# Engine loops unrolled, scores and maximum halves in turns, and the projections moved from VectorE's PSUM ring to ScalarE's score banks

## The chip, the cores and the metric

The kernel runs on one core of a Trainium2 chip. The metric is the time of one execution in microseconds of device time; where several runs are given, it is their median. PE is TensorE, PEld its weight loads, DVE is VectorE, ACT is ScalarE, POOL is GpSimd and SP the queue that issues the DMAs.

## The reference

```python
x = L0_attn_x                                   # (4, 1024, 128)
x = x + attention(layernorm(x))                 # 16 heads of 8, biases on q, k, v and the output
x = x + ffn(layernorm(x))
# ffn: 6 nodes, each an attention of 8 heads of 16 over outputs of earlier nodes
for c in range(6):
    q = ew[c, 0] * (nodes[in_q] @ We[eq] + be[eq])
    k = ew[c, 1] * (nodes[in_k] @ We[ek] + be[ek])
    v = ew[c, 2] * (nodes[in_v] @ We[ev] + be[ev])
    o = mha(q, k, v, Wq[c], Wk[c], Wv[c], Wo[c])      # softmax over 1024 keys
    nodes[c] = act_w[c] * o + q
out = layernorm(nodes[5]) * ln_g + ln_b
```

The softmax is over all 1024 keys of a batch entry. Everything is float32. The scores are formed from three bfloat16 parts of q and of k, six products of parts stacked along the contraction.

## The kernel before

The work is 32 steps of one shape. Steps 0 to 7 are the first attention, two per batch entry with 8 of the 16 heads each; steps 8 to 31 are the six nodes times four batch entries. A step needs, in this order: the projections k, q1, q and v; the maximum of every row of scores (so that the exponential can be taken of score minus maximum, the maximum going in as three more contraction rows, "mrow"); the scores again, transposed, with their exponentials; the product of the probabilities with v (PV), with a row of ones for the denominators; the output projection.

The kernel is a software pipeline written by hand. Iteration g (from -2 to 32) carries the scores, exponentials and PV of step g (`has_b`), the maxima of step g+1 (`has_max`) and its v, the projections k, q1 and q of step g+2 (`has_proj`), and the output of step g-1 (`has_out`). Odd attention steps end with a "mid" tail in the iteration after (layer norm of the sum), the last four steps with a "last" tail. An iteration has 32 slots n. A slot has four scores of 128 x 512, two tiles of maxima u = 2n and 2n+1 with two halves of 128 x 512 each, and the PV of slot n-2. Slots 1, 2, 4, 6, 11, 15, 17, 20, 28 (`AT_MROW1`, `AT_K`, `AT_Q1`, `AT_Q`, `AT_V`, `AT_OUT`, `AT_T1`, `AT_MROW0`, `AT_T2`) have a "chore" besides.

PSUM is shared so: `sc` has three banks for the scores, filled by PE and emptied by ACT's exponentials (L929), which write `probs`; `ring` has two regions of two banks each, for the maxima and all chores, claimed in the order of `ring_uses`; `acc` is one bank for PV. DVE empties a maximum tile with one reduction over 128 x 1024 (L1231) and the regions of k, q1, q and v with a bias add or copy over 128 x 1024 (L1083, L1077). ACT empties mrow, t1 and t2. `claim` (PE waits until the ring's region is free), `filled` and `evacuated` are the waits on the ring. PE computes q in two stages, q1 = W x_q + b and q = W' q1 + b'; in the attention steps the first weight is the identity, so that q1 is a copy of its input. q1 is also stored to `resid`, from where a node's step adds it back at its output.

In steps 0 to 6 (`paired`) a matmul uses 48 or 51 contraction rows, and heads lie in either half of PE's rows, so that a score and a maximum half of different halves run side by side; the other steps use 96 or 99 rows and four column tiles of 32 (`column_tiles`). PE's order in a slot (its `body`) is score, half, score, half, score, half, score, half where this and the next step are paired (iterations 0 to 5), and two scores, two halves, two scores, two halves elsewhere, with mrow ahead of the first half of the slot and every other chore ahead of the second. `score` waits with a count written out by hand:

```python
before = i - 2 if i >= 3 else (-1, 0, -2)[i]
wait(pe, s["exp_done"], value("scores", g, pair, before))
```

POOL splits k and q into three bfloat16 parts (`split`), which SP stores and loads back in the layout of the scores (`aug_loads`, 24 DMAs of one half). POOL also scales the context by the denominators' reciprocals (`context`), for which the output projection waits.

Iterations 1 to 4 are a loop of two rounds of two iterations, and iterations 9 to 28 one of ten rounds, on every engine (`LOOPS`; SP only has the second). In a loop a wait compares with a register, which an instruction of its own computes. The other iterations are straight code.

Of the kernel before, what the change touches and what calls it, by code (L numbers as in the profile page):

```python
# [25 lines left out]
ALU = mybir.AluOpType  # L26
# [64 lines left out]

def has_out(g):
    return 0 <= g - 1 < STEPS
# [28 lines left out]

def chores(g, n):
# [3 lines left out]
    if n == AT_K and has_proj(g):  # L127
        out.append(("k", 0))
    if n == AT_Q1 and has_proj(g):
        out.append(("q1", 0))  # L130
    if n == AT_Q and has_proj(g):
        out.append(("q", 0))
    if n == AT_V and has_max(g):
        out.append(("v", 0))
# [21 lines left out]
def per_iteration(g):  # L156
    b, m, a, o, t = has_b(g), has_max(g), has_proj(g), has_out(g), tail(g)
    return {
        "scores": 4 * SLOTS * b,
# [35 lines left out]
LOOPS = [(1, 2), (9, 10)]  # L195
# [28 lines left out]
def preln_attention_cell(nc, x, Wq, bq, Wk, bk, Wv, bv, Wo, bo, ew, act_w, We, be, fWq, fWk, fWv, fWo, ln_g, ln_b, out):  # L224
# [24 lines left out]
    with ExitStack() as ctx:  # L249
# [104 lines left out]
        def claim(pe, g, pair, use):  # L354
# [7 lines left out]
            return ring[:, r]  # L362

# [91 lines left out]
        def _(sp):  # L455
# [140 lines left out]
            def body(g, pair):  # L596
# [38 lines left out]
                if has_proj(g):  # L635
                    hold(sp, s["parts_stored"], value("proj", g, pair, 32, 32))
                    if has_b(g):
                        hold(sp, s["scores_ready"], value("scores", g, pair, 64))
                    aug_loads(g, 0)
# [19 lines left out]
                if g < STEPS:  # L659
                    n = g + 1  # L660
                    if has_proj(g):
                        evacuated(sp, g, pair, ("q", 0))
                        hold(sp, s["q1_stored"], value("proj", g, pair, 16, 16))
                    if has_max(g):
                        evacuated(sp, g, pair, ("v", 0))
# [11 lines left out]
                if has_proj(g) and g > G0:  # L677
                    if has_b(g):
                        hold(sp, s["scores_ready"], value("scores", g, pair, 128))
# [24 lines left out]

            for g in range(G0, LOOPS[1][0]):
                body(g, None)
            iterations(sp, body, LOOPS[1][0])
# [6 lines left out]
        def _(pe):  # L714
# [40 lines left out]
            def project(g, pair, use, w, src):  # L755
                region = claim(pe, g, pair, use)
                for half in range(2):
                    last = pe.matmul(region[:, half, :], w, src[:, 512 * half:512 * half + 512], start=True, stop=True)  # L758
                last.then_inc(s["ring_full"], 1)

            def chore(g, pair, use):
                kind, hg = use
                w, src_k, src_q = (w_a, xk, xq) if g > G0 else (st_a[:, 0, :], x_out[1], x_out[1])
                if kind == "k":
                    wait(pe, s["loaded"], value("loads", g + 1, pair))
                    project(g, pair, use, w[:, 2 * D:3 * D], src_k)
                elif kind == "q1":
                    project(g, pair, use, w[:, 0:D], src_q)
                elif kind == "q":
                    evacuated(pe, g, pair, ("q1", 0))  # L770
                    project(g, pair, use, w[:, D:2 * D], q1)
                elif kind == "v":
                    pe.wait_ge(s["loaded"], value("loads", g + 1, pair))
                    region = claim(pe, g, pair, use)
                    for k in range(NB):
                        last = pe.matmul(region[:, k // 4, 128 * (k % 4):128 * (k % 4) + 128],  # L776
                                         xv[:, 128 * k:128 * k + 128], w_v[:, :], start=True, stop=True)
                    last.then_inc(s["ring_full"], 1)
                elif kind == "mrow":
# [25 lines left out]
            def score(g, pair, n, j):  # L805

                i = 4 * n + j
# [448 lines left out]
```

## Time and profile before

| | |
|---|---|
| median of 3 runs | 3278.85 us (3277.76 to 3282.3) |
| the profiled execution | 3271.45 us |
| its span | 3269.7 us |
| mean granted TensorE clock | 0.968 of full speed |
| PE busy | 3080.4 us, 94% |
| DVE busy | 2711.5 us, 83% |
| ACT busy | 2233.4 us, 68% |
| POOL busy | 813.8 us, 25% |
| DMA queues | 39.3% of 16 engines' span, 91 GB/s |

The span is that of the profiled execution, from its first instruction to its last; the execution's own time is 1.75 us more, and the median of the runs 7.4 us more than that. Busy shares are of the span. A window of the trace counts as one iteration when it starts at one iteration's first maximum on DVE and ends at the next one's; it then holds 64 reductions (65 where the cut falls into one).

### The profile page before, as it was taken

The numbers are of one execution on the slowest core, as the hardware profiler recorded it, in microseconds if no ns is written. First come the engines' busy times: TensorE is split into PE (matmuls) and PEld (weight loads), VectorE is DVE, ScalarE is ACT, GpSimd is POOL, SyncE is SP. The second block draws the span as 40 slices with busy tenths as digits, with TensorE's granted clock in tenths as the row PEclk, the third lists the DMA queues.
The fourth block names the chain that finished last, engine by engine and source line by source line (L and its number), as shares of the span: only waits on it lengthen the run. The fifth ranks groups of instructions, "written<-read, shape, count | busy, mean of one in ns | idle before, by whom it ended". The sixth has DMA issues, their size and how long they took to land.

```text
span 3269.7 us, 96897 instructions
## 1 busy us (share of the span) xinstructions
PE 3080.4 (94%) x37357; PEld 1136.6 (35%) x37357; DVE 2711.5 (83%) x2626; ACT 2233.4 (68%) x4306; POOL 813.8 (25%) x698
## 2 busy tenths in 40 slices
PE   4799989999999999999999999999999999999994
PEld 3122222222333334334343443434334333433331
DVE  7889989898888888888888888888888888888841
ACT  0067777776777777767777776767767677777783
POOL 1212212323221222221122222122222112222223
PEclk7589999999999999999999999999999999999997
DMA  6312222343534453434454443545344445444211
GB/s 161 122 46 80 74 82 81 97 104 67 115 85 100 99 111 92 88 88 92 89 111 101 101 81 76 111 89 109 93 83 99 87 92 108 100 101 81 57 30 35
DMA packets 167223, 296.09 MB, mean 91 GB/s; under 512 B 36855, under 2 KB 67211, under 8 KB 166630
## 3 DMA queue, kind: packets, MB, share of 16 engines
q1 hardware_dynamic: 166780, 289.79, 39.3%
q8 instruction: 327, 5.36, 0.8%
q14 instruction: 116, 0.95, 0.1%
HBM read 193.17 MB, written 96.50 MB: 89 GB/s over the span
## 4 chain that ended last, share of the span: by engine, by line
PE 80%; DVE 11%; issue 6%; ACT 2%; POOL 0%; DMA 0%; DVEq 0%; ACTq 0%; POOLq 0%; SPq 0%
PE sc L813 24%; PE acc L844 23%; PE ring L824 22%; DVE mx L1231 9%; PE ring L758 6%; PE ring L776 2%; PE ring L792 2%; ACT probs L929 2%; PE ring L802 0%; ACT ctx_t L945 0%; DVE xhat L1206 0%; DVE q L1083 0%; DVE stats L1185 0%; DMA xt<-rest_t 0%; ACT xtok L907 0%
## 5 line engine op out<-in xcount | busy, mean ns | idle before, releaser
L929 ACT ACTIVATE probs<-sc 128x512 f32<-128x512 f32 x4096 | 2153.7, 602 | 807.0 <-PE sc L813 799.1
L1231 DVE TENSOR_REDUCE mx<-ring 128x1 f32<-128x1024 f32 x2048 | 2420.3, 1218 | 303.3 <-PE ring L824 298.8
L824 PE MATMUL ring<-k_aug,q_aug 96*32 96x512 bf16 (+1 forms) x13696 | 1280.0, 383 | 49.1 <-DVE mx L1231 36.7
L813 PE MATMUL sc<-q_aug,k_aug 99*32 99x512 bf16 (+1 forms) x13696 | 1259.1, 382 | 44.9 <-issue 29.0
L844 PE MATMUL acc<-probs,v_sb 128*32 128x512 f32 x8192 | 1068.8, 596 | 2.8 <-ACT ctx_t L945 1.8
L813 PEld LDWEIGHTS sc<-q_aug,k_aug 99*32 99x32 bf16 (+1 forms) x13696 | 386.6, 95 | 1165.7 <-ACT probs L929 916.6
L824 PEld LDWEIGHTS ring<-k_aug,q_aug 96*32 96x32 bf16 (+1 forms) x13696 | 391.0, 96 | 446.5 <-DVE mx L1231 167.7
L988 POOL TENSOR_TENSOR ctx_t<-ctx_t,rden_b 128x2048 f32<-128x2048 f32 x32 | 146.1, 4566 | 690.2 <-DMA rden_b<-rdens 690.2
L844 PEld LDWEIGHTS acc<-probs,v_sb 128*32 128x32 f32 x8192 | 230.3, 109 | 235.5 <-issue 46.3
L399 POOL CAST msp<-mx 128x32 bf16<-128x32 f32 x64 | 13.4, 209 | 1182.3 <-DVE mx L1231 1182.1
L1083 DVE TENSOR_SCALAR q<-ring,w_a 128x1024 f32<-128x1024 f32 x62 | 79.6, 1284 | 48.1 <-PE ring L758 48.1
L399 POOL CAST ksp<-k 128x1024 bf16<-128x1024 f32 x31 | 32.1, 1036 | 279.3 <-DVE k L1083 279.1
L913 ACT ACTIVATE mrow_sb<-ring 108x256 bf16<-108x256 f32 x64 | 24.5, 383 | 106.1 <-PE ring L784 106.1
L1217 DVE SCALAR_TENSOR_TENSOR node_t<-ring,w_o,res_sb 128x1024 f32<-128x1024 f32 x32 | 41.1, 1285 | 67.1 <-PE ring L792 67.1
L792 PE MATMUL ring<-ctx_t,w_o 128*128 128x512 f32 x128 | 65.0, 631 | 22.2 <-issue 21.6
L945 ACT ACTIVATE ctx_t<-acc 128x512 f32<-128x512 f32 x128 | 76.0, 594 | 1.6 <-PE acc L844 1.6
L990 POOL TENSOR_TENSOR ctx_t<-ctx_t 128x1024 f32<-128x1024 f32 x32 | 75.9, 2372 | 2.5
L406 POOL TENSOR_TENSOR qsp<-rest,qsp 128x1024 bf16<-128x1024 f32 x32 | 69.3, 2167 | 2.6
L401 POOL TENSOR_TENSOR rest<-q,qsp 128x1024 f32<-128x1024 f32 x32 | 68.9, 2153 | 2.6
L758 PE MATMUL ring<-xk,w_a 128*128 128x512 f32 x124 | 64.6, 645 | 2.7 <-DVE mx L1231 2.6
L776 PE MATMUL ring<-w_v,xv 128*128 128x128 f32 x512 | 66.9, 285 | 0.2 <-DVE mx L1231 0.2
L401 POOL TENSOR_TENSOR rest<-k,ksp 128x1024 f32<-128x1024 f32 x31 | 66.4, 2141 | 2.5
(116 smaller groups left out, 963.5 us busy)
## 6 DMA issues: line engine op xcount, KB each, us to landing
k_aug<-parts_k SPq DMA_DIRECT2D x300, 128.0 KB
q_aug<-parts_q SPq DMA_DIRECT2D x300, 128.0 KB
parts_k<-ksp SPq DMA_DIRECT2D x32, 768.0 KB, 4.3
parts_q<-qsp SPq DMA_DIRECT2D x32, 768.0 KB, 3.6
resid<-q SPq DMA_DIRECT2D x32, 512.0 KB, 2.8
xv<-xt SPq DMA_DIRECT2D x32, 512.0 KB, 4.9
res_sb<-resid SPq DMA_DIRECT2D x32, 512.0 KB, 5.6
rden_b<-rdens SPq DMA_DIRECT2D x256, 64.0 KB, 2.3
```

The source lines that it names most:

```text
L401: eng.tensor_tensor(tmp, src, parts[0], ALU.subtract).then_inc(step, 1)
L758: last = pe.matmul(region[:, half, :], w, src[:, 512 * half:512 * half + 512], start=True, stop=True)
L776: last = pe.matmul(region[:, k // 4, 128 * (k % 4):128 * (k % 4) + 128], xv[:, 128 * k:128 * k + 128], w_v[:, :], start=True, stop=True)
L792: last = pe.matmul(region[:, half, :], w_o[:, 0:D], ctx_t[:, (g - 1) % 2, 0, 512 * half:512 * half + 512], start=True, stop=True)
L813: last = pe.matmul(sc[m, i % 3, :], k_aug[rows, g % 2, h, 128 * kc + m.start:128 * kc + m.stop], q_aug[rows, g % 2, h, 512 * qh:512 * qh + ...
L824: last = pe.matmul(region[m, half, :], q_aug[rows, par, h, 128 * qb + m.start:128 * qb + m.stop], k_aug[rows, par, h, 512 * half:512 * hal ...
L844: last = pe.matmul(acc[32 * j:32 * j + 32, :], v_sb[:, par, kc, GROUP * hg + j, :], probs[:, t_in % PRING, j, :], start=kc == 0, stop=kc == 7)
L929: act.activation(probs[:, n % PRING, score_head(g, j), :], sc[:, i % 3, :], ACT.Exp).then_inc(s["exp_done"], 1)
L945: act.activation(ctx_t[:, par, q // 2, 512 * (q % 2):512 * (q % 2) + 512], acc[:, :], ACT.Copy).then_inc(s["acc_free"], 1)
L988: pool.tensor_tensor(part, part, rden_b[:, :, :], ALU.mult).then_inc(s["ctx_step"], 1)
L1083: dve.tensor_scalar(tile[:, :], flat(region), w[:, 3 * D + col:3 * D + col + 1], None, ALU.add).then_inc(free, 1)
L1231: dve.tensor_reduce(mx[:, u // 32, u % 32 // 4, h:h + 1], region, AX.XY, ALU.max).then_inc(free, 1)
```

## The change

- `LOOPS` is empty: all 35 iterations are straight code on all engines, and all waits are for constants.
- In PE's `body`, the scores and the maximum halves alternate in every iteration, except in iteration 6, where this step is paired and the next is not, which keeps two and two. Iterations 0 to 5 alternated already.
- k, q1, q and v are no chores any more (`projections`). Each is made in two halves of 128 x 512, and a half is one use of the three score banks, in one order with the scores (`sc_uses`): in a slot two scores, then the projections, then two scores. In iterations 0 to 5 the halves stand in two slots following each other, elsewhere both in one slot. ACT empties them (`projected`): k, q1, q by an Identity activation with the bias, v by two copies per half. DVE no longer has them. `sc_claim`, `sc_filled` and `sc_emptied` replace the count written by hand and the ring's waits.
- `has_q1`: the steps of the first attention have no q1; q is made from x directly, and q1 is not stored for them.
- SP asks for the next iteration's inputs before it waits for the stores of a mid tail (in iteration 8 after the one of them that they need).

```diff
+def has_q1(g):
+    return has_proj(g) and g + 2 >= ATTN_STEPS
+def projections(g, n):
+    at = [("k", AT_K)] * has_proj(g) + [("q1", AT_Q1)] * has_q1(g) + [("q", AT_Q)] * has_proj(g) + [("v", AT_V)] * has_max(g)
+    apart = int(paired(g) and paired(g + 1))
+    return [(kind, half) for kind, slot in at for half in range(2) if n == slot + half * apart]
+def sc_uses(g):
+    uses = []
+    for n in range(SLOTS):
+        scores = [("s", 4 * n + j) for j in range(GROUP)] if has_b(g) else []
+        uses += scores[:2] + projections(g, n) + scores[2:]
+    return uses
...
-LOOPS = [(1, 2), (9, 10)]
+LOOPS = []
...
+        def sc_claim(pe, g, pair, use):
+            at = sc_uses(g).index(use)
+            if at >= 3:
+                wait(pe, s["exp_done"], value("sc", g, pair, at - 2))
+            else:
+                last = [m for m in range(len(sc_uses(g - 1)) if g > G0 else 0) if m % 3 == at]
+                if last:
+                    wait(pe, s["exp_done"], value("sc", g, pair, last[-1] + 1 - len(sc_uses(g - 1))))
+            return sc[:, at % 3]
...
-                    evacuated(sp, g, pair, ("q1", 0))
-                    sp.dma_start(resid[st + STEPS], q1[:, :]).then_inc(s["q1_stored"], 16)
+                    if has_q1(g):
+                        sc_emptied(sp, g, pair, ("q1", 1))
+                        sp.dma_start(resid[st + STEPS], q1[:, :]).then_inc(s["q1_stored"], 16)
...
+                    if g == ATTN_STEPS:
+                        hold(sp, s["xt_stored"], value("mid", g, pair, 16, 16))
+                    loads_for(n, pair)
                     if tail(g) == "mid":
                         hold(sp, s["xt_stored"], value("mid", g, pair, 16, 16))
                         hold(sp, s["tok_stored"], value("mid", g, pair, 16, 16))
-                    loads_for(n, pair)
...
+            def projection(g, pair, use):
+                kind, half = use
+                w, src_k, src_q = (w_a, xk, xq) if g > G0 else (st_a[:, 0, :], x_out[1], x_out[1])
+                if use in (("k", 0), ("v", 0)):
+                    wait(pe, s["loaded"], value("loads", g + 1, pair))
+                if use == ("q", 0) and has_q1(g):
+                    sc_emptied(pe, g, pair, ("q1", 1))
+                bank = sc_claim(pe, g, pair, use)
+                if kind == "v":
+                    for k in range(4):
+                        at = 512 * half + 128 * k
+                        last = pe.matmul(bank[:, 128 * k:128 * k + 128], xv[:, at:at + 128], w_v[:, :], start=True, stop=True)
+                else:
+                    col, src = {"k": (2, src_k), "q1": (0, src_q), "q": (1, q1 if has_q1(g) else src_q)}[kind]
+                    last = pe.matmul(bank, w[:, D * col:D * col + D], src[:, 512 * half:512 * half + 512], start=True, stop=True)
+                last.then_inc(s["scores_ready"], 1)
...
-                        if paired(g) and paired(g + 1):
+                        if half:
+                            for use in projections(g, n):
+                                projection(g, pair, use)
+                        if paired(g) and not paired(g + 1):
                             for k in range(2):
                                 score(g, pair, n, 2 * half + k)
+                            for k in range(2):
                                 max_scores(g, pair, 2 * n + half, k)
                             continue
-                        if has_b(g):
-                            score(g, pair, n, 2 * half)
-                            score(g, pair, n, 2 * half + 1)
-                        if has_max(g):
-                            max_scores(g, pair, 2 * n + half, 0)
-                            max_scores(g, pair, 2 * n + half, 1)
+                        for k in range(2):
+                            if has_b(g):
+                                score(g, pair, n, 2 * half + k)
+                            if has_max(g):
+                                max_scores(g, pair, 2 * n + half, k)
...
-            evacuated(pe, G0, None, ("q1", 0))
-            evacuated(pe, G0, None, ("q", 0))
...
+                            if j == 2:
+                                for use in projections(g, n):
+                                    projected(g, pair, use)
...
+            def projected(g, pair, use):
+                kind, half = use
+                bank = sc_filled(act, g, pair, use)
+                if kind == "v":
+                    for hg in range(2):
+                        last = act.activation(v_sb[:, (g + 1) % 2, 4 * half:4 * half + 4, GROUP * hg:GROUP * hg + GROUP, DH * hg:DH * hg + DH],
+                                              bank.rearrange("p (k j g e) -> p k j g e", k=4, g=2, e=DH)[:, :, :, hg, :], ACT.Copy)
+                else:
+                    tile, col = {"q1": (q1, 0), "q": (q32, 1), "k": (k32, 2)}[kind]
+                    w = w_a if g > G0 else st_a[:, 0, :]
+                    last = act.activation(tile[:, 512 * half:512 * half + 512], bank, ACT.Identity,
+                                          bias=w[:, 3 * D + col:3 * D + col + 1])
+                last.then_inc(s["exp_done"], 1)
```

How the change moves instructions on PE, around a slot with k in the FFN steps (iteration 9, slot 2; `sc` banks hold scores, `ring` the maxima, `acc` PV, and L758 or L811 is the projection). Before:

```order
L844 MATMUL acc<-probs,v_sb 32x512 x4
L192 REGISTER_ALU
L813 MATMUL sc<-q_aug,k_aug 32x512 x4
L192 REGISTER_ALU
L813 MATMUL sc<-q_aug,k_aug 32x512 x4
L824 MATMUL ring<-k_aug,q_aug 32x512 x8
L192 ISA
L192 REGISTER_ALU
L758 MATMUL ring<-xk,w_a 128x512 x2
```

And with the change, in a step of the same kind:

```order
L879 MATMUL acc<-probs,v_sb 32x512 x4
L848 MATMUL sc<-q_aug,k_aug 32x512 x4
L859 MATMUL ring<-k_aug,q_aug 32x512 x4
L848 MATMUL sc<-q_aug,k_aug 32x512 x4
L859 MATMUL ring<-k_aug,q_aug 32x512 x4
L811 MATMUL sc<-xk,w_a 128x512 x2
L848 MATMUL sc<-q_aug,k_aug 32x512 x4
```

The two scores are no longer next to each other, the register instructions are gone, and k goes to a score bank behind the second half of the first tile, where it went to the ring.

The same on PE around k in an attention iteration (iteration 1, slots 2 and 3). Before:

```order
L844 MATMUL acc<-probs,v_sb 32x512 x4
L192 REGISTER_ALU
L813 MATMUL sc<-q_aug,k_aug 128x512
L824 MATMUL ring<-k_aug,q_aug 128x512
L192 REGISTER_ALU
L813 MATMUL sc<-q_aug,k_aug 128x512
L824 MATMUL ring<-k_aug,q_aug 128x512
L192 ISA
L192 REGISTER_ALU
L758 MATMUL ring<-xk,w_a 128x512 x2
```

And with the change:

```order
L879 MATMUL acc<-probs,v_sb 32x512 x4
L848 MATMUL sc<-q_aug,k_aug 128x512
L859 MATMUL ring<-k_aug,q_aug 128x512
L848 MATMUL sc<-q_aug,k_aug 128x512
L859 MATMUL ring<-k_aug,q_aug 128x512
L811 MATMUL sc<-xk,w_a 128x512
L848 MATMUL sc<-q_aug,k_aug 128x512
L859 MATMUL ring<-k_aug,q_aug 128x512
L848 MATMUL sc<-q_aug,k_aug 128x512
L859 MATMUL ring<-k_aug,q_aug 128x512
L879 MATMUL acc<-probs,v_sb 32x512 x4
```

Each half of k now has a slot of its own, between the second and the third score, with a PV between the halves.

## Rows read from the trace of the kernel before

**Rows 1.** The page: busy us (share of the span) xinstructions, and the chain.
```profile
PE 3080.4 (94%) x37357; PEld 1136.6 (35%) x37357; DVE 2711.5 (83%) x2626; ACT 2233.4 (68%) x4306; POOL 813.8 (25%) x698
...
PE 80%; DVE 11%; issue 6%; ACT 2%; POOL 0%; DMA 0%; DVEq 0%; ACTq 0%; POOLq 0%; SPq 0%
```

**Rows 2.** Windows by iteration, DVE's maxima alone (L1231): stretch, length, busy (x), clock.
```profile
87.20:179.00 91.80, 75.42 (x65) 0.54 0.30 90
...
268.70:356.90 88.20, 75.05 (x64) 1.00 0.31 85
356.90:455.70 98.80, 75.22 (x65) 0.98 0.28 81
...
544.50:637.70 93.20, 75.20 (x65) 1.00 0.26 70
...
829.60:925.60 96.00, 75.73 (x64) 1.00 0.48 105
...
1024.70:1119.40 94.70, 75.72 (x64) 1.00 0.47 109
...
1024.70:2951.10 1926.40, 1514.73 (x1280) 1.00 0.45 96
```

**Rows 3.** Timeline, iterations 10 and 11 (loop, back edge), PE then ACT: start, us.
```profile
1207.85 0.60 PE L813 MATMUL sc<-q_aug,k_aug 99*32 99x512 bf16 x8
...
1210.47 0.61 PE L813 MATMUL sc<-q_aug,k_aug 99*32 99x512 bf16 x8
...
1215.87 0.62 PE L813 MATMUL sc<-q_aug,k_aug 99*32 99x512 bf16 x8 [2.62 <-issue]
...
1216.75 1.06 PE L813 MATMUL sc<-q_aug,k_aug 99*32 99x512 bf16 x8
...
1208.29 2.06 ACT L929 ACTIVATE probs<-sc 128x512 f32<-128x512 f32 x4 [0.55 <-PE sc L813]
```

**Rows 4.** Timeline, iteration 7 (straight code), PE, then ACT and DVE.
```profile
905.92 0.60 PE L813 MATMUL sc<-q_aug,k_aug 99*32 99x512 bf16 x8
...
907.29 0.61 PE L824 MATMUL ring<-k_aug,q_aug 96*32 96x512 bf16 x8
...
908.59 0.60 PE L813 MATMUL sc<-q_aug,k_aug 99*32 99x512 bf16 x8
...
906.42 2.06 ACT L929 ACTIVATE probs<-sc 128x512 f32<-128x512 f32 x4 [0.61 <-PE sc L813]
...
907.01 2.35 DVE L1231 TENSOR_REDUCE mx<-ring 128x1 f32<-128x1024 f32 x2 [0.32 <-PE ring L824]
```

**Rows 5.** Chain, attention slots: iteration 5 (straight), then iteration 3 (loop).
```profile
708.17 0.99 PE acc L844 x8
...
709.59 0.61 ACT probs L929
...
710.63 0.99 PE acc L844 x8
...
523.67 0.99 PE acc L844 x8
...
526.06 0.99 PE acc L844 x8
```

**Rows 6.** Timeline of PE, iteration 3, around k.
```profile
460.19 1.06 PE L844 MATMUL acc<-probs,v_sb 128*32 128x512 f32 x8
...
461.88 1.98 PE L758 MATMUL ring<-xk,w_a 128*128 128x512 f32 x4
...
464.34 1.06 PE L844 MATMUL acc<-probs,v_sb 128*32 128x512 f32 x8
...
466.91 1.06 PE L844 MATMUL acc<-probs,v_sb 128*32 128x512 f32 x8
```

**Rows 7.** Chain, iteration -1, the projection k.
```profile
92.13 3.77 PE ring L758 x4
```

More of the change, by code:

```diff
@@ L126, in chores @@
         out.append(("mrow", 1))
[L127 to L134, printed above, removed]
     if n == AT_OUT and has_out(g):
@@ L362, in claim, with sc_after, sc_filled, sc_emptied @@
             return ring[:, r]
+        def sc_after(g, pair, use, before=0):
+            at = sc_uses(g - before).index(use) + 1
+            return value("sc", g, pair, at - before * len(sc_uses(g - 1)))
+        def sc_claim(pe, g, pair, use):
[7 more added lines that the diff above has]
+            return sc[:, at % 3]
+        def sc_filled(act, g, pair, use):
+            act.wait_ge(s["scores_ready"], sc_after(g, pair, use))
+            return sc[:, sc_uses(g).index(use) % 3]
+        def sc_emptied(eng, g, pair, use):
+            eng.wait_ge(s["exp_done"], sc_after(g, pair, use))
+            if eng.engine == mybir.EngineType.SP and pair is not None:
+                eng.sem_inc(s["sp_tick"], 1)
         def mrow_total(step, pair):
@@ L637, in body @@
                     if has_b(g):
-                        hold(sp, s["scores_ready"], value("scores", g, pair, 64))
+                        hold(sp, s["scores_ready"], sc_after(g, pair, ("s", 63)))
                     aug_loads(g, 0)
@@ L678, in body @@
                     if has_b(g):
-                        hold(sp, s["scores_ready"], value("scores", g, pair, 128))
+                        hold(sp, s["scores_ready"], sc_after(g, pair, ("s", 127)))
                     aug_loads(g, 1)
@@ L703, in _ @@
                 load(raw[:, at:at + NODES, :], w.rearrange("c p d -> p c d"), 2)
-            for g in range(G0, LOOPS[1][0]):
-                body(g, None)
-            iterations(sp, body, LOOPS[1][0])
+            iterations(sp, body)
             hold(sp, s["final_stored"], 16 * B)
@@ L752, in jobs @@
                     last.then_inc(s["prep_jobs"], 1)
[L755 to L759, printed above, removed]
+            def projection(g, pair, use):
[14 more added lines that the diff above has]
+                last.then_inc(s["scores_ready"], 1)
@@ L761, in chore @@
             def chore(g, pair, use):
                 kind, hg = use
[L763 to L779, printed above, removed]
+                if kind == "mrow":
@@ L805, in score @@
             def score(g, pair, n, j):
-                i = 4 * n + j
-                before = i - 2 if i >= 3 else (-1, 0, -2)[i]
-                wait(pe, s["exp_done"], value("scores", g, pair, before))
+                bank = sc_claim(pe, g, pair, ("s", 4 * n + j))
                 hg, qh, kc = n // 16, n // 8 % 2, n % 8
@@ L812, in score @@
                 for m in column_tiles(g):
-                    last = pe.matmul(sc[m, i % 3, :], k_aug[rows, g % 2, h, 128 * kc + m.start:128 * kc + m.stop],
+                    last = pe.matmul(bank[m, :], k_aug[rows, g % 2, h, 128 * kc + m.start:128 * kc + m.stop],
                                      q_aug[rows, g % 2, h, 512 * qh:512 * qh + 512], start=True, stop=True)
@@ L838, in pv @@
                 hg, kc = t_in // 16, t_in % 8
-                pe.wait_ge(s["exp_done"], value("scores", g, pair, 4 * (t + 1)))
+                pe.wait_ge(s["exp_done"], sc_after(g, pair, ("s", 4 * t_in + 3), int(t < 0)))
                 if kc == 0:
@@ L1063, in _ @@
                 dve.tensor_copy(st_a[:, h, 0:D], ident[:, :])
-            def chore(g, pair, use):
-                kind, hg = use
-                if kind not in ("k", "q1", "q", "v"):
-                    return
-                region, free = filled(dve, g, pair, use)
-                if kind == "v":
-                    if g == G0 + 1:
-                        dve.wait_ge(s["prep_stored"], 16 * N_STORED)
-                    for hg in range(2):
-                        last = dve.tensor_copy(v_sb[:, (g + 1) % 2, :, GROUP * hg:GROUP * hg + GROUP, DH * hg:DH * hg + DH],
-                                               flat(region).rearrange("p (k j g e) -> p k j g e", k=NB, g=2, e=DH)[:, :, :, hg, :])
-                    last.then_inc(free, 1)
-                else:
-                    tile, col = {"q1": (q1, 0), "q": (q32, 1), "k": (k32, 2)}[kind]
-                    w = w_a if g > G0 else st_a[:, 0, :]
-                    dve.tensor_scalar(tile[:, :], flat(region), w[:, 3 * D + col:3 * D + col + 1], None,
-                                      ALU.add).then_inc(free, 1)
             def second_operands():
@@ L1211, in body @@
                         maximum(g, pair, 2 * n)
-                    for use in chores(g, n):
-                        chore(g, pair, use)
                     if n == AT_OUT and has_out(g):
```

23 lines of the change are left out of this document (12 added, 11 removed).

## The prediction

> **What bounds the kernel now.** I read the page first: PE is busy 94% of the span, DVE 83%, ACT 68%, and the chain that ended last is PE for 80% [rows 1]. The average hides three regimes, so next come windows cut at DVE's first maximum of an iteration (64 maxima each) [rows 2]: attention iterations take 88.2 us (93.2 with a middle tail), FFN iterations 94.7 inside the loop and 96.0 in straight code. Then one slot of each regime.
>
> In an FFN slot PE never rests: two scores, two halves of a maximum tile, the same again, four PV matmuls. It takes 2.62 us in the loop (1207.85 to 1210.47) [rows 3] and 2.67 in straight code (905.92 to 908.59) [rows 4]. Between two groups of four column tiles PE needs 0.215 us, so eight groups and a PV of 0.86 make 2.58 with no wait; what lies above is one wait. With three score banks, the fourth score needs the bank of the first, whose exponential starts 0.50 us after the score in straight code (905.92 to 906.42) and 0.44 in the loop (1207.85 to 1208.29) [rows 3, 4], and takes 0.60.
>
> An attention slot pairs scores and maxima in two row halves and is short on PE. In straight code it is a chain through ACT: PV, score, exponential, fourth score, PV, 2.46 us (708.17 to 710.63); in the loop 2.39 (523.67 to 526.06), where DVE's two maxima set it too [rows 5].
>
> At a loop's back edge PE waits 2.62 us for nothing that the profile shows and then runs a few groups at half the granted clock (eight score matmuls in 1.06 us against 0.61) [rows 3].
>
> **The change, part by part.**
>
> *No loops.* The twenty looped FFN iterations took 1926.4 us where twenty of 94.7 (an iteration with no edge in it) make 1894: nine edges cost 32.4. The attention loop has one edge: 98.8 against 93.2 for the same kind of iteration, 5.6 [rows 2]. Straight code has no such gap in any iteration outside the loops. Gain **38.0**.
> The price is the later start of ScalarE, 0.06 us per slot [rows 3, 4]. In four attention iterations that were looped, 24 or so plain slots go from 2.39 to 2.46 [rows 5]: 4 x 24 x 0.065, loss **6.2**. In the FFN it depends on the next part.
> The Trainium skill (Runtime: NRT & Kernel Launch, "Instruction fetch mechanics") says that a taken branch breaks the sequential prefetch, and that straight code streams with its boundaries mostly hidden. With the edges the rows agree; with the second half they do not quite, since straight slots are 0.06 slower. By the page alone the 6.2 would be 0.
>
> *Scores and maximum halves in turns* (iterations 7 to 30; 6 keeps its order). With score, half, score, half the scores start at 0, 0.43, 0.86 and 1.29 of the slot instead of 0, 0.22, 0.86 and 1.07. The first exponential is over at 0.50 + 0.60 = 1.10 [rows 4]: too late for 1.07, in time for 1.29. So the slot becomes 2.58, in straight code too. What speaks against it: the second tile's first half now claims its ring region at 1.08 rather than 1.29. DVE's second maximum of a slot that begins at 905.92 is over at 907.01 + 2.35 = 909.36, 3.44 after the start, and the region is claimed again at 2.58 + 1.08 = 3.66 [rows 4]. That leaves 0.22 us for a semaphore and a weight load: enough, but thin.
> Bounds: 0 gained on the looped slots and the straight penalty kept at one end, all of 0.03 (looped) or 0.09 (straight) at the other. I take the latter, as the chain of both waits gives it. About 26 of 32 slots are plain: 20 x 26 x 0.034 = 17.7, 4 x 26 x 0.09 = 9.4. Gain **27.1**.
>
> *Projections through the score banks.* PE's work stays the same: four passes, 1.98 us together [rows 6]. In the FFN a projection slot was PE's work plus the slot already, so moving the evacuation from DVE to ACT gains nothing; ACT gets some 10 halves more beside 128 exponentials, and has a third of its time free [rows 1]. It delays no exponential that PE waits for: within a projection slot the scores need banks three uses back, and each half takes PE 1 us against ACT's 0.6. **0**.
> In attention it matters, as PE has slack there. A projection slot took 464.34 - 460.19 = 4.15 us against 2.39 [rows 5, 6], and the slot behind it 2.57, 0.18 longer: 1.95 each, in four projections. Now each half (1.0 us of PE) stands between the second and third pair. ACT's first exponential runs beneath it, and the fourth score, needing the bank of the second (its exponential is over at about 1.6), starts at 1.65 instead of 1.13 of the slot. So +0.5 per half, 1.0 per projection. Bounds: +0.3 (all but the last third of PE's microsecond hidden) and +1.0 (nothing hidden, as before). Gain on k, q and v 3 x 0.95 = 2.85 per iteration, six iterations: **17.1**.
>
> *No q1 in attention.* Six iterations lose a whole projection of 1.95: **11.7**. SP also loses one 512 KB store each, on which nobody waits.
>
> *Iteration -1* is bound by DVE and a PE at the lower clock. Its 91.8 us hold 75.4 of maxima [rows 2], so four projections and an mrow cost 16.4. Each held PE 3.77 us [rows 7] and then DVE for an evacuation, about 3.8 on DVE's line. Three remain, and DVE, which had one maximum in stock, idles nearly as long under each as before: one projection and a little less, an estimate of **4.5** (bounds 3.8 and 6.5). *Set-up*: q no longer waits for q1, one projection of PE (2 us at the upper clock [rows 6], up to 3.77) and one evacuation by DVE; the SP queue that ends the set-up waits for q's parts, and has loads of its own before them. I take **3** of the 2 to 5.
> Iteration 6 keeps q1 and its order: 0. The later loads of middle steps are asked for earlier and nobody waited for them: 0. POOL's chain to the output projection: 0, it has about a microsecond to spare, which is late next if the slots shrink more than I think.
>
> **Sum**: 38.0 - 6.2 + 27.1 + 0 + 17.1 + 11.7 + 4.5 + 3 = 95.2. The profiled execution took 3271.45 us (span 3269.7), so 3176.3; the median shown is 7.4 above it, 3278.85, so I forecast **3183.7** as the median, say 3184.
>
> **Rivals.**
> 1. *The straight penalty stays in the FFN* (the thin margin in the ring takes what the turns give). For: DVE's two maxima already fill 2.35 of the slot [rows 4]. Then looped FFN iterations go to 96.0, +1.3 each, 26 worse than now, instead of 27.1 better: 3184 + 53 = 3237. Chance 0.12.
> 2. *Straight code is as quick as the loop* in attention, as the page cited has it, and a half hides in the slack (+0.3): 6.2 + 6 x 3 x 0.4 = 13 better, 3171. For: the loop's slot is already near DVE's two maxima; against: [rows 5] show the chain. Chance 0.10.
> 3. *Projections hide nothing in attention*: their exponentials stack up in three banks and PE waits as before for DVE. 17.1 less: 3201. Chance 0.07.
> 4. *Slower, by the ring.* The second tile's claim comes before DVE has emptied the region, in every slot, and PE waits the whole 0.215 by which the claim moved. 24 x 32 x 0.215 = 165: 3184 + 165 = 3349. It decides from 95/768 = 0.124 us of wait per slot. Against: the 0.22 us computed above, and that DVE's work per slot is 2.35 in 2.58. Chance 0.06.
> The change may also not do what it says, if straight code ten times as long stalls in fetching: straight iterations show no such gap, so that is inside rival 1.
>
> **How the numbers follow.** Forecast 0.65. The predicted time is its own. The range takes in the forecast with its bounds (attention halves from +0.3 to +1.0, half of rival 1's loss), rivals 2 and 3: 3160 to 3225; outside lie rivals 1 and 4. What a measurement can tell from no change is 0.2%, 6.6 us. Only rival 4 reaches there; a wait near 0.124 would give no change: faster 0.94, same 0.02, slower 0.04.
>
> **What would show it.** Iterations 7 to 30 all at 93.6 to 94 with slots of 2.58, score and half 0.215 apart: turns right; 2.67 or more with PE waiting for DVE: rival 1 or 4. No 2.6 us of "issue" and no granted clock under 1.0 between 460 and 3200 us. Attention iterations at 83 to 85 (88 to 90 with a middle tail), plain slots 2.46, projection slots about 2.95. ACT's first exponential 0.50 after its score. DVE's busy share well under 83% of the span. It would be wrong if PE waited for ACT behind a projection, if the output projection waited for POOL, or if straight FFN slots kept 2.67.

## The result, and the profile after

The changed kernel takes **3232.77 us** (median of 4 runs, 3226.82 to 3234.7), where the kernel before, run beside it, takes 3278.31 (4 runs, 3276.07 to 3282.3). The ratio is 0.9857, 95% interval 0.984 to 0.9874: 45.5 us faster. The forecast was 3184, 94 us faster, with a range from 3160 to 3225. The profiled execution took 3226.82 us, its span is 3224.3.

The page of the changed kernel answers to [rows 1]; two of its costliest groups stand with it, whose last number is the time that PE waited for the releaser named:

```profile
PE 3046.5 (94%) x37325; PEld 1190.5 (37%) x37325; DVE 2562.1 (79%) x2466; ACT 2384.1 (74%) x4610; POOL 813.9 (25%) x698
...
PE 81%; DVE 11%; ACT 4%; issue 2%; SPq 1%; DMA 1%; POOL 0%; ACTq 0%; POOLq 0%; DVEq 0%
...
L859 PE MATMUL ring<-k_aug,q_aug 96*32 96x512 bf16 (+1 forms) x13696 | 1560.1, 382 | 60.3 <-DVE mx L1260 46.5
L848 PE MATMUL sc<-q_aug,k_aug 99*32 99x512 bf16 (+1 forms) x13696 | 1527.4, 381 | 28.2 <-ACT probs L967 19.2
```

"issue" fell from 6% of the chain to 2%: the back edges are gone. DVE lost 149 us of work and ACT gained 151, as the move of the projections says. PE bounds the kernel as before. In the same view, PE's wait for DVE's maxima was 36.7 us before and is 46.5 now: a first sign of the ring.

Windows by iteration, DVE's maxima alone, as in [rows 2] (stretch, length, busy (x), clock, DMA share, GB/s): iterations -1, 1, 2, 7, 8, 10, and then 9 to 28 together.

```profile
82.10:167.00 84.90, 75.10 (x64) 0.56 0.31 90
...
254.10:340.20 86.10, 75.69 (x65) 1.00 0.30 80
340.20:430.80 90.60, 75.87 (x64) 1.00 0.28 75
795.90:891.40 95.50, 75.78 (x64) 1.00 0.45 98
891.40:991.30 99.90, 76.05 (x64) 1.00 0.39 81
1087.10:1182.50 95.40, 75.78 (x64) 1.00 0.44 96
...
991.30:2903.70 1912.40, 1515.92 (x1280) 1.00 0.45 96
```

An FFN iteration was to take about 93.8 us (94.7 less 26 times 0.034) and takes 95.4. That is 0.6 less than straight code before (96.0), but 0.7 *more* than an iteration in the loop (94.7) [rows 2].

Now slots. A plain FFN slot, in the chain of waits (start, us, what):

```profile
1171.08 0.22 PE sc L848 x4
1171.29 0.22 PE ring L859 x4
...
1172.60 0.22 PE ring L859 x4
1172.82 0.86 PE acc L879 x8
1173.68 0.19 PE sc L848
```

It takes 1173.68 - 1171.08 = 2.60 us here; from one PV to the next, the median over iterations 9 to 28 is 2.607. The five groups left out are like the others, and PE waits for nobody. For comparison the same slot of the kernel before, inside the loop:

```profile
1205.41 0.43 PE sc L813 x8
1205.84 0.43 PE ring L824 x8
1206.27 0.45 PE sc L813 x8
1206.72 0.43 PE ring L824 x8
1207.16 0.86 PE acc L844 x6
```

The late fourth score is the 0.45 where 0.43 would do: 0.02 us, not the 0.034 of the forecast. And the eight groups with no wait take 1.74 together (0.218 each), not 8 x 0.215 = 1.72. So the turns had 0.01 us to give in a looped slot: its median over the same iterations was 2.613.

The third regime is the slot with mrow. PE in iteration 9 (timeline: start, us; in brackets the idle time before and what ended it):

```profile
1148.47 1.05 PE L879 MATMUL acc<-probs,v_sb 128*32 128x512 f32 x8
1149.34 0.30 PE L821 MATMUL ring<-identb,msp 128*12 128x128 bf16 x8
1149.44 0.41 PE L848 MATMUL sc<-q_aug,k_aug 99*32 99x512 bf16 x4
1150.24 0.40 PE L859 MATMUL ring<-k_aug,q_aug 96*32 96x512 bf16 x4 [0.39 <-DVE mx L1260]
```

The chain of the same kernel, at that moment:

```profile
1147.83 2.37 DVE mx L1260 x2
1150.20 0.04 issue
1150.24 0.40 PE ring L859 x4
```

The half at 1150.24 would start at 1149.66 (0.22 behind the score), but its region holds a maximum that DVE finishes at 1150.20: mrow has taken one of the two regions, so the half claims the region of the last maximum and not of the one before it. Such a slot takes 3.31 us, where it took 3.06 in the loop and 3.00 in straight code; there are two in each iteration. Slot 9, where DVE comes late from a reciprocal of 0.54 us, takes 2.83 instead of 2.61. The chain in iteration 10:

```profile
1114.79 1.23 DVE mx L1260
1116.02 0.46 DVE rden L1250
1116.47 1.09 DVE mx L1260
1117.56 0.04 issue
1117.61 0.40 PE ring L859 x4
```

Slot 0 takes 2.71; that is a score bank and not the ring, as `mixed_rot` shows below. These four together are 0.25 + 0.25 + 0.22 + 0.10 = 0.82, against the 0.7 by which an iteration grew; the rest is the 0.01 or less in each plain slot.

In attention, each half of a projection costs 0.68 us (chain, iteration 1; the slot from 261.08 to 264.21 holds a half, the next one does not):

```profile
261.08 0.99 PE acc L879 x8
262.08 0.32 PE sc L848
...
262.40 0.21 PE sc L848
...
262.62 1.05 PE sc L811 x2
263.67 0.32 PE sc L848
...
263.99 0.21 PE sc L848
...
264.21 0.99 PE acc L879 x8
265.20 0.33 PE sc L848
...
266.66 1.00 PE acc L879 x8
```

3.13 us with a half, 2.45 without. ACT no longer appears in the first: PE's own work fills it, 0.99 + 0.53 + 1.05 + 0.53.

### The profile page after: what moved, and what is told of

It reads as the page before. It is cut to its first block, busy times and chain, and to the rows that moved or that the text cites. A ratio compares the mean times of both kernels' runs of the same rounds, so it can differ in the third digit from the quotient of the medians.

```text
span 3224.3 us, 86493 instructions
## 1 busy us (share of the span) xinstructions
PE 3046.5 (94%) x37325; PEld 1190.5 (37%) x37325; DVE 2562.1 (79%) x2466; ACT 2384.1 (74%) x4610; POOL 813.9 (25%) x698
## 4 chain that ended last, share of the span: by engine, by line
PE 81%; DVE 11%; ACT 4%; issue 2%; SPq 1%; DMA 1%; POOL 0%; ACTq 0%; POOLq 0%; DVEq 0%
PE acc L879 25%; PE sc L848 25%; PE ring L859 22%; DVE mx L1260 9%; PE sc L811 5%; ACT probs L967 3%; PE sc L808 2%; PE ring L829 2%; PE ring L839 0%; ACT ctx_t L999 0%; SPq L498 0%; DVE xhat L1237 0%; SPq L609 0%; DMA xt<-rest_t 0%; DVE stats L1216 0%
## 5 line engine op out<-in xcount | busy, mean ns | idle before, releaser
L859 PE MATMUL ring<-k_aug,q_aug 96*32 96x512 bf16 (+1 forms) x13696 | 1560.1, 382 | 60.3 <-DVE mx L1260 46.5
L848 PE MATMUL sc<-q_aug,k_aug 99*32 99x512 bf16 (+1 forms) x13696 | 1527.4, 381 | 28.2 <-ACT probs L967 19.2
L848 PEld LDWEIGHTS sc<-q_aug,k_aug 99*32 99x32 bf16 (+1 forms) x13696 | 418.5, 95 | 899.3 <-ACT probs L967 539.7
L859 PEld LDWEIGHTS ring<-k_aug,q_aug 96*32 96x32 bf16 (+1 forms) x13696 | 411.3, 96 | 639.1 <-DVE mx L1260 344.6
L985 ACT ACTIVATE q<-sc,w_a 128x512 f32<-128x512 f32 x110 | 75.6, 687 | 45.4 <-PE sc L811 43.9
L808 PE MATMUL sc<-w_v,xv 128*128 128x128 f32 x512 | 68.7, 286 | 0.0
L980 ACT ACTIVATE v_sb<-sc 128x256 f32<-128x256 f32 x128 | 42.1, 381 | 35.1 <-PE sc L808 35.1
L808 PEld LDWEIGHTS sc<-w_v,xv 128*128 128x128 f32 x512 | 61.4, 195 | 16.6 <-issue 14.1
```

Of the source, the lines that this page charges most:

```text
L808: last = pe.matmul(bank[:, 128 * k:128 * k + 128], xv[:, at:at + 128], w_v[:, :], start=True, stop=True)
L848: last = pe.matmul(bank[m, :], k_aug[rows, g % 2, h, 128 * kc + m.start:128 * kc + m.stop], q_aug[rows, g % 2, h, 512 * qh:512 * qh + 512] ...
L859: last = pe.matmul(region[m, half, :], q_aug[rows, par, h, 128 * qb + m.start:128 * qb + m.stop], k_aug[rows, par, h, 512 * half:512 * hal ...
```

## The experiments

Each time is a median, beside runs of the kernel before on the same chip; the kernel before took 3275.65 to 3280.89 in them.

### Four points on the way: loops, projections, turns, q1

`unroll_only` is the kernel before with one line changed:

```diff
-LOOPS = [(1, 2), (9, 10)]
+LOOPS = []
```

> The kernel before with its loops written out, and nothing else. My theory: the ten back edges go (-38 us), but straight code starts ScalarE's exponential 0.06 us later, so the twenty FFN iterations go from 94.7 to the 96.0 us of iteration 7 (+26) and four attention iterations lose 1.5 each (+6): about 3272 us, 6 below the kernel before. Plain FFN slots 2.67, mrow slots about 3.0. Rival (straight code costs nothing of its own): 3240. Rival (a program that is straight all over stalls in fetching): above 3280.

`two_two_q1` is the changed kernel without two of its parts (the order two and two outside attention, and q1 kept in attention):

```diff
 def has_q1(g):
-    return has_proj(g) and g + 2 >= ATTN_STEPS
+    return has_proj(g)
...
-                        if paired(g) and not paired(g + 1):
-                            for k in range(2):
-                                score(g, pair, n, 2 * half + k)
-                            for k in range(2):
-                                max_scores(g, pair, 2 * n + half, k)
+                        if paired(g) and paired(g + 1):
+                            for k in range(2):
+                                score(g, pair, n, 2 * half + k)
+                                max_scores(g, pair, 2 * n + half, k)
                             continue
-                        for k in range(2):
-                            if has_b(g):
-                                score(g, pair, n, 2 * half + k)
-                            if has_max(g):
-                                max_scores(g, pair, 2 * n + half, k)
+                        if has_b(g):
+                            score(g, pair, n, 2 * half)
+                            score(g, pair, n, 2 * half + 1)
+                        if has_max(g):
+                            max_scores(g, pair, 2 * n + half, 0)
+                            max_scores(g, pair, 2 * n + half, 1)
```

> The changed kernel with two parts undone: scores and maximum halves two and two as before, and q1 kept in the attention steps; so it is the loops written out and the projections in the score banks. My theory: against the loops written out alone the FFN gains nothing (96.0 per iteration, the evacuations lay beside PE's work), and in attention a projection costs 2 x 0.68 = 1.36 us instead of 1.94, so 6 x 4 x 0.58 = 14 us less, and a few in iteration -1: about 3257. Rival (the exponentials are held up by the projections in the FFN): FFN iterations above 96.3 and no gain in all, 3272 or more.

`q1_kept` has only the first of these two hunks, `two_two` only the second.

> The changed kernel with q1 kept in the attention steps, all else as changed. My theory: a whole projection comes back in each of six attention iterations, now at 1.36 us (+8), one at the lower clock in iteration -1 (+3.7) and the wait of q for q1 in the set-up (+3): about 3248, 15 above the changed kernel. Rival (q1 was hidden in attention): within 3 of 3233. Against the kernel with two and two and q1 it shows the turns alone: my theory -9 us, the forecast said -27.

> The changed kernel with scores and maximum halves two and two again outside the paired iterations. My theory: the plain FFN slot goes back from 2.61 to 2.67 us (25 x 0.06 = +1.5 per iteration), but the two mrow slots go from 3.31 to about 3.0 and the slot behind DVE's reciprocal from 2.83 to 2.67 (-0.9 together), +0.5 per iteration, 24 iterations: about 3242, 9 above the changed kernel. Rival (the turns are worth what was forecast, and something else took the gain): 3260, +27, with mrow slots still at 3.3.

| kernel | us | range | ratio to before, 95% |
|---|---|---|---|
| unroll_only | 3271.37 | 3269.16 to 3279.0 | 0.9988 (0.9979 to 0.9998) |
| two_two_q1 | 3256.96 | 3250.14 to 3260.47 | 0.9935 (0.9921 to 0.9948) |
| q1_kept | 3243.6 | 3238.46 to 3246.3 | 0.9898 (0.9883 to 0.9913) |
| two_two | 3243.7 | 3240.94 to 3254.41 | 0.9905 (0.9889 to 0.9921) |
| changed kernel | 3232.77 | 3226.82 to 3234.7 | 0.9857 (0.984 to 0.9874) |

The last row is from the runs of the result, where the kernel before took 3278.31; the four above it ran beside 3275.65. All four lie within 5 us of what was expected once the changed kernel's slots had been read. By the medians the parts are worth: no loops 4 us (1 to 7 by the interval), the projections (with SP's order) 14, the turns 11 to 13, no q1 in attention 11 to 13. By the ratios they are 4, 17, 12 to 16 and 10 to 13. Unrolling alone gives so little because the 38 us of edges are paid back in the FFN at once: its iterations go from 94.7 to 96.0. The chain of one of its slots shows how (start, us, what):

```profile
1203.21 0.43 PE sc L811 x8
1203.64 0.43 PE ring L822 x8
1204.07 0.51 PE sc L811 x8
1204.58 0.43 PE ring L822 x8
1205.02 0.86 PE acc L842 x8
```

The second pair of scores takes 0.51: the fourth score waits for the first exponential, which in straight code starts 0.06 us later. The turns take that wait away (0.22 + 0.22, above), 0.06 of 2.67 in each slot, and lose part of it in the mrow slots and slot 9.

### Turns in the loops

`turns_only` is the kernel before, loops kept, with the turns; `loops_back` is the changed kernel with the old `LOOPS`. The first one's core:

```diff
-                        if has_b(g):
-                            score(g, pair, n, 2 * half)
-                            score(g, pair, n, 2 * half + 1)
-                        if has_max(g):
-                            max_scores(g, pair, 2 * n + half, 0)
-                            max_scores(g, pair, 2 * n + half, 1)
+                        for k in range(2):
+                            if has_b(g):
+                                score(g, pair, n, 2 * half + k)
+                            if has_max(g):
+                                max_scores(g, pair, 2 * n + half, k)
```

> The kernel before, loops and all, with scores and maximum halves in turns outside the paired iterations. My theory: in the loop a plain slot was 2.61 us already and stays there, since eight intervals of 0.218 and a PV of 0.86 make 2.61; the mrow slots go from 3.06 to 3.3 and the slot behind the reciprocal from 2.61 to 2.83, +0.7 per looped iteration: 3278 + 14 = 3292, slower than before. Rival (the forecast: the turns bring a slot to 2.58 and save 0.9 per iteration): 3260.

> The changed kernel with both loops back, all else as changed. My theory: ten back edges return (+38), the four looped attention iterations gain 1.5 each (-6), and the FFN slots stay at 2.61 since with the turns no exponential is waited for: about 3265, 32 above the changed kernel. In a looped iteration the first exponential starts 0.44 us after its score, in straight code 0.50. Rival (straight code slows the FFN with the turns too): FFN slots under 2.60 in the loop, 3250 or less.

`turns_only`: 3324.08 us (3318.57 to 3328.6), ratio 1.0131 (1.0113 to 1.0149). `loops_back`: 3290.7 us (3289.46 to 3296.6), ratio 1.0032 (1.002 to 1.0044). Both expectations missed, low by 32 and 26 us. The sign of the first theory held: with the loops kept, the turns cost time. Its slots came much as expected (medians 2.61 plain, 2.83 for slot 9; with mrow 3.34 and, in slot 1, 3.48). What was not foreseen is for the most part at the back edge. The chain of `turns_only` there:

```profile
1223.93 0.86 PE acc L844 x8
1224.80 3.61 issue
1228.41 0.62 PE sc L813 x4
1229.03 0.43 PE ring L824 x4
...
1232.01 1.71 PE acc L844 x6
```

PE sits idle for 3.61 us instead of 2.62 [rows 3], and then runs a whole slot at the lower of its two clocks, 1.2 GHz: 0.43 us a group and 1.71 a PV, twice the usual. This slot takes 8.04 us where it took 6.20 (from the first PV matmul to the next slot's first, by their records). In `loops_back` the idle piece is 4.08 us and the slot 8.50. Over the nine back edges of the FFN the idle piece is 2.50 to 3.00 us in the kernel before (mean 2.66), 2.23 to 4.06 in `turns_only` (3.56) and 3.74 to 4.15 in `loops_back` (3.96). The granted clock falls to half behind five, eight and nine of them, and twice as long (6.8 us instead of 3.4) behind none, two and seven. In all, the stretches at half clock between 250 and 3050 us come to 23.9, 47.8 and 64.9 us, and to none in the changed kernel. So the longer idle time goes with a longer slow stretch. Why PE is idle longer there with the turns stays open.

The edges are not the whole miss. By slots, the nine edges cost 32 us in iterations 9 to 28 of the kernel before (what slots 0 and 1 take above their usual), 46 in `turns_only` and 55 in `loops_back`. In `turns_only` slots 22, 27 and 28 are 0.2 to 0.4 us longer than plain ones on average, 17 us in the twenty iterations, and one wait for a load costs 5. In part these longer slots are gaps of 0.6 to 1.3 us on PE that nothing shown ends; their cause is open too.

`loops_back` also shows the price of straight code in attention by itself: iteration 1 takes 84.8 in the loop and 86.1 in the changed kernel, with plain slots of 2.39 and 2.45. That is 0.06 per slot, close to the 0.065 of the prediction.

### The claim that comes too soon

If the mrow slots and slot 9 are long because the turns claim the ring earlier, it must help to keep the turns only where the score banks need them. `mixed` is the changed kernel with two and two in the first half of an FFN slot (in both halves of slot 9):

```diff
-                        if paired(g) and not paired(g + 1):
+                        if not (paired(g) and paired(g + 1)) and (paired(g) or half == 0 or n == 9):
                             for k in range(2):
-                                score(g, pair, n, 2 * half + k)
+                                if has_b(g):
+                                    score(g, pair, n, 2 * half + k)
                             for k in range(2):
-                                max_scores(g, pair, 2 * n + half, k)
+                                if has_max(g):
+                                    max_scores(g, pair, 2 * n + half, k)
                             continue
```

> The changed kernel with another order in FFN slots: the first half of a slot two scores and then two maximum halves, the second half in turns, but slot 9 (behind the reciprocal) two and two in both. My theory: the fourth score still comes after the first exponential, so a slot does not wait (2.60), and the ring's claims behind an mrow and behind the reciprocal come one score later: mrow slots back to 3.06 or less and slot 9 to about 2.67. 24 x (0.01 x 27 + 0.25 x 2 + 0.16) = -22: about 3211. Rival (the stall in the mrow slots has nothing to do with the order): mrow slots stay at 3.3, within 8 of 3233.

3211.47 us (3211.11 to 3216.67), ratio 0.9795 (0.9782 to 0.9808): as expected, and 21 us faster than the changed kernel. Chain in iteration 9, the slot with mrow, whose second half is in turns (the piece of 0.62 is the two halves of the first tile, one behind the other):

```profile
1150.14 2.37 DVE mx L1262 x2
1152.51 0.04 issue
1152.55 0.62 PE ring L859 x8
1153.17 0.22 PE sc L848 x4
...
1154.04 0.86 PE acc L879 x8
```

PE still waits for DVE behind mrow, but the slot takes 3.09 us instead of 3.31, slot 9 2.67 instead of 2.83, and a plain slot 2.60: 0.44 + 0.16 + about 0.2 make the 0.8 by which an iteration shrinks (95.4 to 94.6), 24 times 19 us. Nothing of DVE's work has changed, only when PE asks: between 1000 and 2900 us PE's matmuls wait 6.6 us in all for DVE's maxima, where they wait 15.0 in the changed kernel and 5.8 in the kernel before.

### Where the halves stand, and the bank of slot 0

`together` puts both halves of a projection in one attention slot:

```diff
-    apart = int(paired(g) and paired(g + 1))
+    apart = 0
```

> The changed kernel, with both projection halves of attention in one slot again (they go through the score banks as before). Theory: in attention a half costs 0.68 us because TensorE is held by its columns, and two halves in one slot leave ScalarE nothing to do behind them: the slot becomes about 4.15 us, where two slots of 3.13 less one plain slot of 2.45 make 3.81. That is 0.35 us for each of 18 projections: 3232.8 + 6.3 = 3239 us. Rival: only the columns count and it does not matter where the halves stand: 3233 us. If the halves in turn disturb the slot behind each, then together they are cheaper, below 3230 us.

3232.64 us (3230.72 to 3234.91), ratio 0.9855 (0.9838 to 0.9872). The rival holds: where the halves stand does not matter. The slot with both halves of q takes 3.99, 0.18 more than 2 x 3.13 - 2.45 = 3.81, which is half of what the theory had; k comes out 0.11 cheaper for it (4.00 + 2.45 against 3.43 + 3.13), and an iteration takes 86.3 us instead of 86.1. So a projection costs 1.4 to 1.5 us wherever its halves stand, and in the chain shown above the slot with a half is filled by PE's own matmuls.

`mixed_rot` is `mixed` with the ring of score banks counted on from one iteration to the next (before, each iteration begins at bank 0, and after 136 uses slot 0's first score meets the bank that was used last):

```diff
-            at = sc_uses(g).index(use)
-            if at >= 3:
-                wait(pe, s["exp_done"], value("sc", g, pair, at - 2))
-            else:
-                last = [m for m in range(len(sc_uses(g - 1)) if g > G0 else 0) if m % 3 == at]
-                if last:
-                    wait(pe, s["exp_done"], value("sc", g, pair, last[-1] + 1 - len(sc_uses(g - 1))))
-            return sc[:, at % 3]
+            n = TOTAL[g]["sc"] + sc_uses(g).index(use)
+            wait(pe, s["exp_done"], n - 2)
+            return sc[:, n % 3]
```

> The mixed kernel (3211.5 us), with the ring of the score banks counted on over the iterations, so that the first score of slot 0 takes the bank whose exponential ended two places back and not the one that was issued last. Theory: slot 0 goes from 2.73 us to about 2.62, in some 30 iterations: 3.3 us, 3208 us. Rival: slot 0 is long by the work around the iteration's change itself, and the bank has no share in it: 3211.5 us.

3209.66 us (3206.33 to 3215.07), ratio 0.9789 (0.9774 to 0.9805). The trace shows the mechanism: slot 0 takes 2.60 instead of 2.73, iterations 94.5 instead of 94.6. The gain of 1.8 us lies within the spread of the two kernels' runs, so as a time it is not shown. It is the fastest median of all.

## Why the prediction was wrong

Of the 95.2 us foreseen, the spans of the two profiled executions show 45.4 (their own times 44.6). By stretches of the two traces:

| stretch | forecast | measured |
|---|---|---|
| set-up, to the first maximum | 3 | 5.2 |
| iteration -1 | 4.5 | 6.7 |
| attention, 0 to 5, without the edge | 22.6 | 16.2 |
| iteration 6 | 0 | 0.0 |
| back edges | 38.0 | (38.0) |
| turns: 9 to 28 | 17.7 | -18.4 |
| turns: 7, 8, 29, 30 and what follows | 9.4 | -2.4 |
| sum | 95.2 | 45.3 |

**The term that failed is the turns: +27.1 forecast, -20.8 measured**, and it is almost the whole miss. The two numbers count from the looped slot. The edges' 38.0 stand in brackets because they were not measured again: they are the prediction's own difference of windows, carried over, and what twenty iterations cost now, 1912.4 against 1894, is the -18.4. (Some 4 us of it are four iterations of 96.0 to 96.7 where the others take 95.4.) Both rows together are a plain measurement: iterations 9 to 28 were to gain 50.1 us and gained 14.0. Counted from straight code instead, the forecast had the turns at 27.1 + 26 = 53 us, and the experiments show 11 to 16. Two steps of the term were off, one of size and one of mechanism.
- *The slot.* 2.58 was eight intervals of 0.215; the changed slot has eight of 0.218, which makes 2.61. The 0.215 is real, but it is the interval behind the second of two groups of one product, and the turns do away with these pairs. The looped slot of before, rounded to 2.62, was 2.61 too. A gain of 0.034 a slot was read as the difference of a rounded number and a computed one; over 20 x 26 slots it was worth 17.7 us, and there was 0.01 at most. In straight code the same step put 0.09 where 0.06 was to be had.
- *The plain slots alone were checked for the ring.* The margin of 0.22 us between DVE's maximum and the next claim was right: plain slots have no wait. But the prediction's "about 26 of 32 slots" left the others at zero without a reason, and in three of them the margin is gone. mrow uses a region itself, and in slot 9 DVE comes from a reciprocal. These slots take 0.22 to 0.25 us more than in the loop, about what rival 4 said of every slot. `mixed` shows it: it gives the first half back its old claim, and 21 us come back. Slot 0 was left at zero as well and takes 0.10 more, by its score bank (`mixed_rot`).

By the medians of the slots the first step makes 0.7 us in an iteration and the second 0.8, over 24 iterations some 37 of the 47.9 us. The rest is in single long iterations, in iterations 8 and 29 with their tails, and behind iteration 30; it is not broken down further.

The mechanism by which the turns were to gain did hold: they remove the wait for ACT that straight code has (2.67 to 2.61), and `two_two` without them is 10.9 us slower. So rival 1 in its pure form is not what happened: its iterations would take 96.0, and they take 95.4. That its 3237 lies near the measured time is a coincidence, since attention and set-up came out otherwise as well. What its condition says, that the thin margin in the ring takes what the turns give, is true of three slots in 32.

**Attention: 22.6 forecast, 16.2 measured.** That a half would cost less than its microsecond of PE was right, the size was not: 0.68 us, not 0.5, within the bounds of 0.3 to 1.0. I had followed ACT's chain, and the slot is set by PE's: 0.99 + 0.53 + 1.05 + 0.53 = 3.10, and 3.13 is what a slot with a half takes. Four projections at 1.94 became three at 1.36, 3.7 us an iteration instead of 4.8. The straight code's price was about right: 22.1 - 16.2 = 5.9 against 6.2. Taken alone, q1 was worth 8.7 us in iterations 0 to 5 (535.6 in `q1_kept` against 526.9), since a projection costs less once its evacuation is ACT's.

**Right**: no long gap on PE is left where the back edges were, and no granted clock under 1.0 between 250 and 3050 us; nothing for the FFN projections (4.62 before, 4.63 after) and for iteration 6; PE waits for POOL once, 0.4 us. The size of the edges fits `unroll_only`: 38.0 less 26 in the FFN and 6.2 in attention makes 5.8, and 4.3 was measured. Set-up and iteration -1 gave 4.4 more than forecast.

With the turns at their measured value the sum would have been 95.2 - 47.9 = 47.3, and 3231.6 as the median. Rivals 2, 3 and 4 did not happen as written.

The Trainium skill (Advanced Engine Details and Errata, "Control Flow Timing") gives a compare-and-branch as about 108 ns. The FFN edges here cost PE 2.23 to 4.15 us of idle time, besides the groups at half clock. No run takes an edge apart, so this does not test the page's figure for one instruction; it shows that the figure is no measure of what an edge costs. What the Trainium skill says of boundaries in straight code, as the prediction has it (Runtime: NRT & Kernel Launch, "Instruction fetch mechanics") the traces bear out for the most part: between 820 us and the end's tail of the changed kernel, PE has two gaps of over 0.25 us that nothing shown ends, of 0.89 and 0.40 us. The other straight kernels have one to three such gaps each, and some are as long as an edge's: 3.18 us in `two_two`, 2.40 and 3.42 in `two_two_q1`, each with a stretch at half clock. Whether fetching is their cause no run shows.

## What to carry to other kernels

- A gain per slot that is the difference of a rounded duration and a computed one has to be larger than the rounding before it is multiplied by 500. Measure both from the same kind of row.
- When an order moves a claim on a shared buffer earlier, check the margin in every kind of slot, above all where another user takes a place in the buffer or its consumer comes late. Then move only the claims that need it: here half of the turns keeps all of the gain in the plain slots (2.60) and has under a third of the loss behind mrow (3.09 against 3.00 with no turns and 3.31 with all).
- Unrolling and reordering were each worth little or less than nothing alone (0.9988; 1.0131) and more together. Judge such parts together.

## What had not been expected of the hardware

- A back edge of the same loop costs more when the order of the matmuls in it is finer: over the nine FFN edges PE's idle time was 2.66 us on average before, 3.56 in `turns_only` and 3.96 in `loops_back`, and the stretches at 1.2 GHz behind it were more frequent and longer. The cause is not settled.
- ACT starts its exponential 0.06 us later in straight code than in the loop, on the same wait (slots of 2.45 and 2.39 in attention, `loops_back` against the changed kernel). No run here shows why.
- Groups of four column tiles that alternate between two products start 0.218 us apart. Where two groups of one product stand together, the start behind the second comes 0.215 us after it, and the one behind the first 0.218 to 0.220 (medians between 1000 and 2900 us; `mixed`, which has both orders, and the kernel before agree). This is why half of the turns give a plain slot of 2.600 and all of them 2.607, and it is the likely source of the prediction's 0.215.
